# Two edits to the order of TensorE's work in a two-layer convolution kernel: sums moved ahead of a wait, and two waits exchanged

## The chip, the cores and the metric

The program runs on one core of one Trainium2 chip. The metric is the device time of one execution in microseconds (us), over a batch of 32 images. A core has TensorE (PE in the profile; its weight loads are listed apart as PEld), VectorE (DVE), ScalarE (ACT), GpSimd (POOL) and the queue of SyncE (SP), which issues nearly all the DMAs. Each engine has a sequencer of its own, which works through its instructions in order and stops at each wait for a semaphore.

## The reference, cut to what matters

```
x = x + L0_conv(_gn(x))       # group norm; 3x3 masked convolution 8->32, relu, 32->8
x = x + L1_conv(_gn(x))       # group norm; the rest of the kernel

# L1_conv, per image, 4 groups of 10 channels, 256 x 256 pixels:
h = gconv1x1(concat(x, grid), fc0_w, fc0_b)
for i in range(4):
    h1 = irfft2(modes of rfft2(h) mixed by sp_w1[i], sp_w2[i])   # 24 x 12 modes kept
    h2 = gconv1x1(h, w_w[i], w_b[i])
    h = h1 + h2
    if i < 3: h = gswish(h, betas[i])
h = gswish(gconv1x1(h, fc1_w, fc1_b), betas[3])   # 10 -> 128 channels per group
h = gconv1x1(h, fc2_w, fc2_b)                     # 128 -> 2 channels per group
```

x is (32, 8, 256, 256) in float32, and every product is made in float32. The transforms are matrix products with tables of sines and cosines.

## The kernel before, in words

One loop step is one image. Each engine runs an order written out by hand; nothing is planned by a program. VectorE, ScalarE and SyncE loop over 32 images, and TensorE over 8 turns of 4 images written out one after the other, so that its instructions are not the same ones from image to image. The stages of one image are:

1. The 3x3 convolution in 8 units (`conv1`, `conv2`; L514, L524), the last of which overlaps the column transform of the new x (`first_columns`, L545). `group_sum` (L499) is three tiny products that add up statistics over the partitions.
2. The modes of x. VectorE transposes the columns out of PSUM (L1047, semaphore `s_ft`). TensorE waits for that at L566 and runs 48 products over the rows (L574, semaphore `s_f`). VectorE scales the modes (L1059 to L1068) and makes two products with the spectral weights (L856, semaphore `s_pr`).
3. The sums of layer 0. `summed` (L590) adds the strips of the partitions with 16 small products a call. It is called for the constant term `accl` (a tile in `keep`, written once in the setup) for 4 groups, at L718 and L719, into PSUM bank 6. Then, behind a wait for `s_pr`, it is called for the two products of VectorE. All of them are one accumulation in bank 6. A float32 product is two MATMUL records in the profile, so the constant term stands there as 64 records in each image.
4. For each of four layers: `spin` (L597, products whose result is not used), `inverse_rows` (L615, L619), `pixels` (L697, L707) and, but for the last, the forward transform `columns` and `rows` (L636, L655) and `mode_sums`. VectorE prepares what `inverse_rows` reads (`mixed`, from L1080 on). ScalarE has the normalisation of the lifted image ahead of layer 0's copies (L829; it waits for a DMA of the rows that stage 1 stored), then copies half of the results of `inverse_rows` out of PSUM (L816), and applies the activation to each unit of pixels (L837, L839).
5. The fully connected part, 64 batches (m = 0 to 63) of two positions each, p = 2m and 2m + 1. `fc1(p)` is four products of 31 rows by 128 columns (L737, 8 records) into four PSUM banks. ScalarE applies the activation in two instructions (L844), over one bank and then over three, each of which counts `s_silu` up. `fc2(p)` (L748) brings the 128 channels back to 8 rows of output, two positions added in one bank, and VectorE adds that to the result (L1179, `s_fo`) and so frees the bank. In one batch TensorE's order is `fc1(2m)`, `fc1(2m+1)`, `fc2(2m-2)`, `fc2(2m-1)`. In front of `fc1(2m+1)` stand two waits: for the activation of both positions of the batch before (`s_silu`, L768) and for VectorE's sum of that batch's predecessor (`s_fo`, L770). The values waited for depend on the loop's register, so ahead of each such wait a sequencer instruction (ALU_OP) works out the value.

Of the kernel before, what the change touches and what calls it, by code (L numbers as in the profile page):

```python
# [12 lines left out]
G, SC, WID = 4, 2, 10  # L13
CH = G * WID
LAYERS = 4
KX, KY = 24, 12
# [138 lines left out]
def program(nc, nb, x, conv1_w, conv1_b, conv2_w, conv2_b, lift_t, lift_b, lift_g, mix_w, mix_b, spec_w, betas,  # L155
            fc1_w, fc1_b, fc2_w, fc2_b, fwd_row, turn_id, fwd_col, inv_row, inv_col, grid, gridf, gmean, signs, out):
    with ExitStack() as ctx:
# [40 lines left out]
        accl = keep[:, 0:480]  # L198
# [26 lines left out]
        PS = ctx.enter_context(nc.psum_tensor("PS", [128, 8, 512], F32))  # L225
# [23 lines left out]
        HEAD_MM2, HEAD_X1, HEAD_OUT, HEAD_FO = 2, 2, 1, 2  # L249
        FFP = PU * BLOCKS - G  # L250
        STATS_AT = 55
        BATCHES = FFP // 2
# [58 lines left out]
        def fc_bank(p, r):  # L311

            return 4 * (p % 2) + r if r else 4 * (p % 4 in (1, 2))

        def sum_bank(m):

            return 7 if m == BATCHES else fc_bank(2 * m, 0)
# [167 lines left out]
        def _(pe):  # L485
# [3 lines left out]
            for c in range(4):  # L489
                nc.tensor.matmul(PS[32 * c:32 * c + 32, 0, 0:NBLK * CH], liftt, mixw0, start=True, stop=True,  # L490
                                 tile_position=(0, 32 * c))
# [4 lines left out]
            def group_sum(n, r, at):  # L496
                pe.wait_ge(s_stin, at + (r + 1))
                for layout in range(3):
                    mm = nc.tensor.matmul(gnps[n][:, 2 * layout + r:2 * layout + r + 1], gm[:, layout, :], mv[:, 3 * r:3 * r + 1],  # L499
                                          start=True, stop=True)  # L500
                mm.then_inc(s_stps, 1)
# [3 lines left out]
            def image(i):  # L505
# [35 lines left out]
                def first_columns(half, b):  # L541

                    for j in (2 * half, 2 * half + 1):
                        for r in range(4):
                            mm = nc.tensor.matmul(PS[32 * j:32 * j + 24, r, 0:256], fcol[32 * r:32 * r + 32, 4 * (j % 2) + b, :],  # L545
                                                  turnx[32 * r:32 * r + 32, 8 * half:8 * half + 8, 4 * (j % 2) + b, :],
                                                  start=b == 0, stop=b == 3, tile_position=(32 * r, 32 * j))
                    return mm
# [14 lines left out]
                first_columns(1, 2)  # L563
                first_columns(1, 3).then_inc(s_x0, 1)
                group_sum(1, 1, i * 4 + 2)
                pe.wait_ge(s_ft, i * 7 + 1)  # L566
                pe.sem_inc(s_bank, 1)
                turned_x = rows_x.rearrange("p (c r f) -> p c r f", c=C, r=4)
                for r in range(4):
                    for t, (src, dst) in enumerate(((slice(0, 24), slice(0, 24)), (slice(12, 24), slice(0, 12)),  # L570
                                                    (slice(0, 12), slice(12, 24)))):
                        for g in range(G):
                            to = PS[32 * g:32 * g + KX, 5, 0:48].rearrange("p (c f) -> p c f", c=SC)
                            mm = nc.tensor.matmul(to[:, :, dst], rtab[:, 3 + r, t, :],  # L574
                                                  turned_x[:, 2 * g:2 * g + 2, r, src],
                                                  start=(r, t) == (0, 0), stop=(r, t) == (3, 2), tile_position=(0, 32 * g),
                                                  skip_group_check=True)
                mm.then_inc(s_f, 1)

                def summed(bank, g, pick, terms, first, last):  # L580

                    by = terms.rearrange("p (r o k s) -> p r o k s", r=2, o=WID, s=2)
                    for s in range(2):
                        begin, end = first and s == 0, last and s == 1
                        for t in range(2):
                            for back in range(2):
                                p = 64 * t + 32 * back
                                to = bass.AP(PS, 4096 * p + 512 * bank + 120 * g + KY * back,
                                             [[4096, 32], [-KY if back else KY, 2], [2 * KY, 5], [1, KY]])
                                mm = nc.tensor.matmul(to, sums[:, pick, :], by[:, :, t:WID:2, :, s], start=begin, stop=end,  # L590
                                                      tile_position=(0, p), skip_group_check=True)
                    return mm

                def spin(bank, count):

# [64 lines left out]
                def mode_sums(l):  # L660

                    done = i * PR + (SC + (l - 1) * WID)
                    for n in range(WID):
                        pe.wait_ge(s_pr, done + (n + 1))
                        for g in sorted({group_of(0, n), group_of(3, n)}):
                            strips = [a for a in range(4) if group_of(a, n) == g]
                            pick = 4 if len(strips) == 4 else 5 + strips[0] // 2
                            first = n == 0 or group_of(0, n - 1) < g and group_of(3, n - 1) < g
                            last = n == WID - 1 or group_of(0, n + 1) > g
                            mm = summed(1, g, pick, ring[n % 4], first, last)  # L670
                        mm.then_inc(s_sum, 1)
# [43 lines left out]
                        rows(lay, False)  # L715
                        rows(lay, True)

                for g in range(G):  # L718
                    summed(6, g, g, accl, g == 0, False)  # L719
                for n in range(SC):  # L720
                    pe.wait_ge(s_pr, i * PR + (n + 1))
                    for g in range(G):
                        mm = summed(6, g, g, prod[n], False, n == SC - 1)
                    mm.then_inc(s_sum, 1)
# [7 lines left out]
                def fc1(p):  # L732

                    u, kg = divmod(p, BLOCKS)
                    k, g = divmod(kg, G)
                    for r in range(4):
                        mm = nc.tensor.matmul(PS[:, fc_bank(p, r), :], f1w[32 * r:32 * r + 31, k, g, :],  # L737
                                              hmem[32 * r:32 * r + 31, g * PART + u * ROW2:g * PART + u * ROW2 + ROW2],
                                              start=True, stop=True, tile_position=(32 * r, 0))
                        if r in (0, 3):  # L740
                            mm.then_inc(s_fc1, 1)

                def fc2(p, bank, first):

                    u, kg = divmod(p, BLOCKS)
                    k, g = divmod(kg, G)
                    for c in range(4):
                        mm = nc.tensor.matmul(PS[32 * c:32 * c + 32, bank, :], f2w[:, k, g, :],  # L748
                                              act(p)[:, c, :],
                                              start=first, stop=not first, tile_position=(0, 32 * c))  # L750
                    return mm
# [4 lines left out]
                for m in range(BATCHES + 1):  # L756
                    if m < BATCHES:
                        if m:
                            pe.wait_ge(s_silu, i * (2 * FFP) + (4 * m - 1))
                        if m == STATS_AT:  # L760
                            group_sum(0, 0, i * 4 + 4)
                            pe.wait_ge(s_stin, i * 4 + 6)
                        if m == STATS_AT + 1:
                            group_sum(0, 1, i * 4 + 4)
                            pe.wait_ge(s_var, i * 2 + 3)
                        fc1(2 * m)
                        if m:
                            pe.wait_ge(s_silu, i * (2 * FFP) + 4 * m)  # L768
                        if m > 1:
                            pe.wait_ge(s_fo, i * BATCHES + (m - 1 + HEAD_FO))  # L770
                        fc1(2 * m + 1)
                    if m:
                        pe.wait_ge(s_silu, i * (2 * FFP) + (4 * m + (m < BATCHES)))
                        fc2(2 * m - 2, sum_bank(m), True)
                        fc2(2 * m - 1, sum_bank(m), False).then_inc(s_fc2, 1)

            if nb >= TURNS:
                with pe.Fori(0, nb // TURNS) as j:
                    for k in range(TURNS):
                        image(j * TURNS + k)  # L780
            for k in range(nb - nb % TURNS, nb):
                image(k)
# [500 lines left out]
```

## Time and profile before

| | us |
|---|---|
| median of 3 runs | 16871.61 |
| lowest, highest | 16854.23, 16873.06 |
| the profiled execution | 16896.35 |
| its span, first to last instruction | 16894.6 |
| TensorE busy | 15978.7 (95%) |
| ScalarE busy | 10807.5 (64%) |
| VectorE busy | 7427.4 (44%) |
| mean granted TensorE clock | 0.979 |

The profile tells of one execution. The share of busy time of TensorE is of its MATMUL records, which overlap each other, and so it isn't TensorE at its peak. In a timeline, a record "x8" is eight neighbouring instructions merged; its duration is from the first start to the last end. The square bracket is the time for which the engine was idle before, and what released it.

### The profile page before, as it was taken

To read this page: it belongs to the slowest core of one execution; us is meant where nothing else is said; L and a number is where in the kernel's file an instruction comes from. 1 tells how busy PE (TensorE), PEld (TensorE's weight loads), DVE (VectorE), ACT (ScalarE), POOL (GpSimd) and SP (SyncE) were. 2 spreads that over 40 slices of the span, in tenths; PEclk is the share of its full clock that TensorE was granted. 3 is DMA by queue.
4 is the path that set the end of the run, shared out by engine and by line. 5 is a ranking of instruction groups with operands and counts; after the bars stand their busy time and mean duration, and the time that the engine had idled before them with its cause. 6 is when DMAs were issued, how large, how long until landed. Compare 5 with 4: busy or idle time off the path is not lost.

```text
span 16894.6 us, 550984 instructions
## 1 busy us (share of the span) xinstructions
PE 15978.7 (95%) x240662; PEld 6755.8 (40%) x240662; DVE 7427.4 (44%) x9196; ACT 10807.5 (64%) x10372; POOL 66.5 (0%) x101
## 2 busy tenths in 40 slices
PE   4999999999999999999999999999999999999999
PEld 2344433344433444334444334443344433344333
DVE  4344543344434445434454334444344543345433
ACT  1765567755677655676556676557665567655667
POOL 0000000000000000000000000000000000000000
PEclk9999999999999999999999999999999999999999
DMA  1111111111111111111111111111111111111111
GB/s 45 43 34 43 39 40 43 34 46 39 38 46 38 40 39 42 39 46 34 43 39 40 43 37 43 38 42 40 43 37 42 38 40 44 34 43 38 40 43 35
DMA packets 512280, 679.95 MB, mean 40 GB/s; under 512 B 90930, under 2 KB 483338, under 8 KB 493718
## 3 DMA queue, kind: packets, MB, share of 16 engines
q1 hardware_dynamic: 507318, 642.77, 14.4%
q8 instruction: 1950, 31.95, 0.8%
q14 instruction: 604, 4.95, 0.1%
q10 hardware_dynamic: 2408, 0.28, 0.0%
HBM read 507.45 MB, written 135.27 MB: 38 GB/s over the span
## 4 chain that ended last, share of the span: by engine, by line
issue 76%; PE 22%; DVE 1%; ACT 0%; DVEq 0%; POOL 0%; DMA 0%; POOLq 0%; ACTq 0%; SPq 0%
PE PS L737 6%; PE PS L748 5%; PE PS L707 3%; PE PS L697 2%; PE PS L636 2%; PE PS L590 1%; PE PS L514 1%; PE PS L619 0%; PE PS L524 0%; PE PS L655 0%; ACT work L844 0%; PE PS L615 0%; POOL mv L1199 0%; DVEq L1120 0%; DVE work L1080 0%
## 5 line engine op out<-in xcount | busy, mean ns | idle before, releaser
L737 PE MATMUL PS<-hmem,fcw 31*128 31x512 f32 x32768 | 4479.7, 639 | 203.0 <-ACT work L844 57.3
L844 ACT ACTIVATE work<-PS 128x512 f32<-128x512 f32 (+1 forms) x4480 | 4231.5, 1028 | 477.8 <-PE PS L737 461.8
L737 PEld LDWEIGHTS PS<-hmem,fcw 31*128 31x128 f32 x32768 | 1301.3, 183 | 3321.2 <-ACT work L844 916.4
L837 ACT ACTIVATE hmem<-PS 128x2048 f32<-128x2048 f32 x1056 | 1983.1, 1878 | 758.6 <-PE PS L707 758.6
L1108 DVE STREAM_TRANSPOSE work<-hmem 128x2048 f32<-128x2048 f32 x864 | 1997.5, 2312 | 546.8 <-ACT hmem L837 502.9
L748 PE MATMUL PS<-work,fcw 128*32 128x512 f32 x17920 | 2192.8, 603 | 0.0
L1179 DVE SCALAR_TENSOR_TENSOR work<-PS,work 128x512 f32<-128x512 f32 x1056 | 730.7, 692 | 3143.1 <-PE PS L748 3143.1
L707 PEld LDWEIGHTS PS<-invc,gst 24*128 24x128 f32 x22528 | 1514.0, 330 | 1253.0 <-issue 1246.6
L844 ACT ACTIVATE gst<-PS 128x512 f32<-128x512 f32 (+1 forms) x2048 | 1994.0, 1037 | 1.5 <-PE PS L737 1.3
L707 PE MATMUL PS<-invc,gst 24*128 24x256 f32 x22528 | 1966.6, 463 | 1.6 <-issue 1.4
L816 ACT ACTIVATE gst<-PS 128x528 f32<-128x528 f32 (+1 forms) x384 | 201.0, 538 | 2634.4 <-PE PS L615 1601.0
L844 ACT ACTIVATE hmem<-PS 128x512 f32<-128x512 f32 (+1 forms) x1664 | 1613.1, 1021 | 141.6 <-PE PS L737 67.6
L1179 DVE SCALAR_TENSOR_TENSOR wspec<-PS,wspec 128x512 f32<-128x512 f32 x640 | 442.8, 692 | 1956.8 <-PE PS L748 1956.8
L697 PE MATMUL PS<-hmem,mix 30*32 30x512 f32 x33792 | 1236.8, 601 | 27.2 <-DVE gst L1102 21.4
L636 PE MATMUL PS<-work,fcol 32*24 32x512 f32 x30720 | 1168.8, 550 | 9.7 <-issue 9.0
L748 PEld LDWEIGHTS PS<-work,fcw 128*32 128x32 f32 x17920 | 460.4, 109 | 1566.0 <-issue 648.4
L748 PE MATMUL PS<-gst,fcw 128*32 128x512 f32 x8192 | 1066.2, 592 | 0.0
L590 PE MATMUL PS<-work,sums 128*32 128x120 f32 x22528 | 765.0, 295 | 192.9 <-DVE work L856 164.3
L748 PE MATMUL PS<-hmem,fcw 128*32 128x512 f32 x6656 | 886.4, 605 | 25.5 <-ACT gst L844 25.5
L824 ACT ACTIVATE hmem<-PS,c1b 128x1024 f32<-128x1024 f32 x256 | 285.3, 1114 | 855.8 <-PE PS L514 855.8
L514 PE MATMUL PS<-work,c1w 32*64 32x512 f32 (+1 forms) x12288 | 768.5, 610 | 29.9 <-issue 16.0
L590 PEld LDWEIGHTS PS<-work,sums 128*32 128x32 f32 x22528 | 680.0, 120 | 274.5 <-DVE work L856 232.8
(141 smaller groups left out, 10990.8 us busy)
## 6 DMA issues: line engine op xcount, KB each, us to landing
work<-in_x SPq DMA_DIRECT2D x1518, 128.0 KB, 2.5
wspec<-in_spec_w SPq DMA_DIRECT2D x768, 90.0 KB, 2.1
hmem<-x_d SPq DMA_DIRECT2D x128, 528.0 KB
x_d<-work SPq DMA_DIRECT2D x512, 128.0 KB, 2.9
wspec<-in_spec_w SPq DMA_DIRECT2D x768, 60.0 KB, 2.0
fcw<-fcw_d SPq DMA_DIRECT2D x32, 960.0 KB, 5.4
work<-x_d SPq DMA_DIRECT2D x384, 64.0 KB
wspec<-x_d SPq DMA_DIRECT2D x384, 64.0 KB
```

The costliest lines, as they stand in the source:

```text
L514: mm = nc.tensor.matmul(to[:, :, lo:hi], c1w[32 * r:32 * r + 32, dx, :], rows[32 * r:32 * r + 32, 2 * u:2 * u + 2, lo + dx - 1:hi + dx - 1 ...
L590: mm = nc.tensor.matmul(to, sums[:, pick, :], by[:, :, t:WID:2, :, s], start=begin, stop=end, tile_position=(0, p), skip_group_check=True)
L636: mm = nc.tensor.matmul(to, fcol[32 * r:32 * r + 32, b, :], part[32 * r:32 * r + 32, :, :, b, :], start=b == 0, stop=b == 7, tile_position ...
L697: nc.tensor.matmul(PS[32 * s:32 * s + 32, at + r, :], w, src, start=True, stop=True, tile_position=(32 * r, 32 * s))
L707: mm = nc.tensor.matmul(PS[:, at + r, y * W:y * W + W], gst[32 * r:32 * r + MODES, :, :, 2 * u + y].rearrange("p s o -> p (s o)"), invc[32 ...
L737: mm = nc.tensor.matmul(PS[:, fc_bank(p, r), :], f1w[32 * r:32 * r + 31, k, g, :], hmem[32 * r:32 * r + 31, g * PART + u * ROW2:g * PART + ...
L748: mm = nc.tensor.matmul(PS[32 * c:32 * c + 32, bank, :], f2w[:, k, g, :], act(p)[:, c, :], start=first, stop=not first, tile_position=(0, ...
L824: nc.scalar.activation(hid[u % 2][:, 0:1024], PS[:, bank:bank + 2, :].rearrange("p a b -> p (a b)"), ACT.Relu, bias=c1b[:, 0:1]).then_inc( ...
L837: nc.scalar.activation(unit(u), PS[:, at:at + 4, :], ACT.Silu).then_inc(s_hrow, 1)
L844: nc.scalar.activation(act(p)[:, strips, :], PS[:, bank:bank + (3 if rest else 1), :], ACT.Silu).then_inc(s_silu, 1)
L1108: V.transpose(to, unit(u)).then_inc(s_tr, 1)
L1179: V.scalar_tensor_tensor(rows, PS[:, sum_bank(m), :], f2b[:, 0:1] if nth == 0 else 0.0, rows, ALU.add, ALU.add).then_inc(s_fo, 1)
```

## The change

```
                 first_columns(1, 3).then_inc(s_x0, 1)
                 group_sum(1, 1, i * 4 + 2)
+                def summed(bank, g, pick, terms, first, last):
+                    ...            (the function as before, moved up)
+                for g in range(G):
+                    summed(6, g, g, accl, g == 0, False)
+
                 pe.wait_ge(s_ft, i * 7 + 1)
                 pe.sem_inc(s_bank, 1)
                 ...                (the 48 products of L574)
                 mm.then_inc(s_f, 1)
...
-                for g in range(G):
-                    summed(6, g, g, accl, g == 0, False)
                 for n in range(SC):
                     pe.wait_ge(s_pr, i * PR + (n + 1))
                     for g in range(G):
                         mm = summed(6, g, g, prod[n], False, n == SC - 1)
...
                         fc1(2 * m)
+                        if m > 1:
+                            pe.wait_ge(s_fo, i * BATCHES + (m - 1 + HEAD_FO))
                         if m:
                             pe.wait_ge(s_silu, i * (2 * FFP) + 4 * m)
-                        if m > 1:
-                            pe.wait_ge(s_fo, i * BATCHES + (m - 1 + HEAD_FO))
                         fc1(2 * m + 1)
```

The first edit moves the 32 products (64 records) of the constant term from behind the row products to the place between the last `group_sum` and the wait for VectorE's transpose. The second exchanges the two waits in front of `fc1(2m+1)`. No instruction of another engine is touched, and the number of instructions stays.

## Rows read from the trace of the kernel before

**Rows 1.** The page's busy times, and its granted clock in 40 slices.

```profile
PE 15978.7 (95%) x240662; PEld 6755.8 (40%) x240662; DVE 7427.4 (44%) x9196; ACT 10807.5 (64%) x10372; POOL 66.5 (0%) x101
...
PEclk9999999999999999999999999999999999999999
```

**Rows 2.** The page's costliest group: busy, mean ns, idle before and its releaser.

```profile
L737 PE MATMUL PS<-hmem,fcw 31*128 31x512 f32 x32768 | 4479.7, 639 | 203.0 <-ACT work L844 57.3
```

**Rows 3.** Timeline of weight loads in two batches (start us, us; idle before).

```profile
622.40 0.31 PEld L737 LDWEIGHTS PS<-hmem,fcw 31*128 31x128 f32 x8 [0.84 <-ACT work L844]
623.59 0.32 PEld L737 LDWEIGHTS PS<-hmem,fcw 31*128 31x128 f32 x8 [0.87 <-DVE wspec L1179]
...
626.51 0.31 PEld L737 LDWEIGHTS PS<-hmem,fcw 31*128 31x128 f32 x8 [0.84 <-ACT gst L844]
627.46 0.31 PEld L737 LDWEIGHTS PS<-hmem,fcw 31*128 31x128 f32 x8 [0.63 <-DVE wspec L1179]
...
630.38 0.31 PEld L737 LDWEIGHTS PS<-hmem,fcw 31*128 31x128 f32 x8 [0.84 <-ACT work L844]
```

**Rows 4.** Timeline of ScalarE in the same two batches.

```profile
621.52 1.95 ACT L844 ACTIVATE work<-PS 128x512 f32<-128x512 f32 x2
...
625.38 1.95 ACT L844 ACTIVATE gst<-PS 128x512 f32<-128x512 f32 x2
627.67 2.43 ACT L844 ACTIVATE work<-PS 128x512 f32<-128x512 f32 x3 [0.35 <-PE PS L737]
```

**Rows 5.** Timeline of VectorE in the same two batches.

```profile
622.54 0.69 DVE L1179 SCALAR_TENSOR_TENSOR wspec<-PS,wspec 128x512 f32<-128x512 f32 x1 [3.17 <-PE PS L748]
626.65 0.75 DVE L1179 SCALAR_TENSOR_TENSOR wspec<-PS,f2b,wspec 128x512 f32<-128x512 f32 x1 [3.43 <-PE PS L748]
```

**Rows 6.** Line L770: duration ns min/median/max of TensorE's sequencer instruction.

```profile
L770 PEldq ALU_OP  x1984: 32/32/32, 507.5 to 16881.7; - x199
```

**Rows 7.** Timeline of TensorE around the constant term, first image.

```profile
281.16 0.83 PE L499 MATMUL PS<-mv,gm 128*128 128x1 f32 x6
282.69 1.01 PE L574 MATMUL PS<-work,rtab 128*24 128x48 f32 x94 [0.70 <-DVE work L1047]
...
283.55 1.92 PE L590 MATMUL PS<-keep,sums 128*32 128x120 f32 x62
285.59 0.64 PE L590 MATMUL PS<-work,sums 128*32 128x120 f32 x16
```

**Rows 8.** Timeline of VectorE, the same stretch.

```profile
283.66 0.30 DVE L1056 TENSOR_SCALAR work<-flat,mv 128x48 f32<-128x48 f32 x1
284.11 0.24 DVE L1059 SCALAR_TENSOR_TENSOR work<-PS,mv,work 128x24 f32<-128x24 f32 x1 [0.15 <-PE PS L574]
...
284.88 1.23 DVE L856 TENSOR_TENSOR work<-keep,work 128x480 f32<-128x480 f32 x2
```

**Rows 9.** Timeline of ScalarE before layer 0's pixels, first image.

```profile
290.97 5.36 ACT L829 ACTIVATE hmem<-hmem,mv 128x2048 f32<-128x2048 f32 x2 [15.82 <-DMA hmem<-x_d]
296.24 0.59 ACT L816 ACTIVATE gst<-PS 128x528 f32<-128x528 f32 x1
```

**Rows 10.** Timeline of TensorE in the constant term of the eighth image.

```profile
3936.88 1.25 PE L590 MATMUL PS<-keep,sums 128*32 128x120 f32 x36
3941.32 1.61 PE L590 MATMUL PS<-keep,sums 128*32 128x120 f32 x25 [3.20 <-issue]
```

**Rows 11.** Waits of TensorE (total us, times, longest us).

```profile
PE PS L590 <- issue: 49.6, 29, 5.0
```

**Rows 12.** Stretches: length; busy of PE, PEld, DVE, ACT, POOL; PEclk; DMA.

```profile
3939.20:3942.60 3.40, 1.28 (x28) 1.23 (x32) 0.57 (x3) 0.00 (x0) 0.00 (x0) 0.75 0.41 117
...
7060.70:7101.60 40.90, 40.90 (x494) 17.39 (x491) 19.63 (x10) 19.11 (x12) 0.00 (x0) 0.50 0.11 25
...
7045.60:7576.20 530.60, 509.15 (x7538) 212.06 (x7526) 229.88 (x284) 337.68 (x324) 2.05 (x3) 0.96 0.15 40
6534.90:7045.60 510.70, 492.35 (x7548) 209.43 (x7539) 230.03 (x282) 337.57 (x324) 2.10 (x4) 0.99 0.16 41
```

More of the change, by code:

```diff
@@ L565, in image, with summed @@
                 group_sum(1, 1, i * 4 + 2)
+                def summed(bank, g, pick, terms, first, last):
+                    by = terms.rearrange("p (r o k s) -> p r o k s", r=2, o=WID, s=2)
+                    for s in range(2):
+                        begin, end = first and s == 0, last and s == 1
+                        for t in range(2):
+                            for back in range(2):
+                                p = 64 * t + 32 * back
+                                to = bass.AP(PS, 4096 * p + 512 * bank + 120 * g + KY * back,
+                                             [[4096, 32], [-KY if back else KY, 2], [2 * KY, 5], [1, KY]])
+                                mm = nc.tensor.matmul(to, sums[:, pick, :], by[:, :, t:WID:2, :, s], start=begin, stop=end,
+                                                      tile_position=(0, p), skip_group_check=True)
+                    return mm
+                for g in range(G):
+                    summed(6, g, g, accl, g == 0, False)
                 pe.wait_ge(s_ft, i * 7 + 1)
@@ L578, in image @@
                 mm.then_inc(s_f, 1)
[L580 to L592, printed above, removed]
                 def spin(bank, count):
@@ L716, in pixels @@
                         rows(lay, True)
-                for g in range(G):
-                    summed(6, g, g, accl, g == 0, False)
                 for n in range(SC):
@@ L766, in image @@
                         fc1(2 * m)
+                        if m > 1:
+                            pe.wait_ge(s_fo, i * BATCHES + (m - 1 + HEAD_FO))
                         if m:
                             pe.wait_ge(s_silu, i * (2 * FFP) + 4 * m)
-                        if m > 1:
-                            pe.wait_ge(s_fo, i * BATCHES + (m - 1 + HEAD_FO))
                         fc1(2 * m + 1)
```

## The prediction

> **What bounds the kernel now.** I read the busy times first: TensorE is busy 95% of the span, and every slice after the first has a 9 [rows 1]. The clock's digits are all 9 too, and yet the mean granted clock is 0.979: here and there it falls to its lower level. So what ends a stage is TensorE's own order, or a wait that TensorE sits in for a moment. The costliest group is the first product of the fully connected part, with 203 us of idle time in front of it over 32,768 records [rows 2]. That part is where the second edit works, so I read one pair of batches by engine.
>
> In the weight loads [rows 3] the group at 622.40 is `fc1(2m)` of a batch with odd m, and 623.59 is its `fc1(2m+1)`: 1.19 us later. In the even batch that follows, the same step takes from 626.51 to 627.46, 0.95 us. So the odd batch stalls by about 0.23 us and the even one runs at TensorE's own pace. ScalarE tells why: its pair of activations for the batch before ends at 621.52 + 1.95 = 623.47, and the weights load 0.12 us later [rows 4]. VectorE's sum had been done since 622.54 + 0.69 = 623.23 [rows 5]. The trace puts the stall down to VectorE only because that wait stands last in the order. In the even batch VectorE's sum ends at 627.40, after ScalarE's 627.33, and the load follows at 627.46, 0.06 us after it.
>
> A pair of batches takes 630.38 - 622.40 = 7.98 us [rows 3], and it closes as a cycle: the even batch's `fc1(2m)` releases ScalarE, which had been idle for 0.35 us [rows 4]; ScalarE works four instructions on and releases the odd batch's `fc1(2m+1)`; from there TensorE goes at its own pace to the next even `fc1(2m)`. Each hundredth that the odd release comes earlier is a hundredth off the pair.
>
> For the first edit I read TensorE around the constant term [rows 7]. It is idle 0.70 us in front of L574 (up to 282.69) and then runs the row products until 282.69 + 1.01 = 283.70. The constant term runs from 283.51 to 283.55 + 1.92 = 285.47, and the products of VectorE start at 285.59. All of the constant term lies beside VectorE's chain from L1059 to L856 [rows 8]. It costs 0.1 us at most today.
>
> **Part 1: the exchanged waits.** The value for the wait on `s_fo` is worked out by a sequencer instruction of 32 ns at L770, 1984 of them, 62 in each image [rows 6]. Before, it stands between ScalarE's release and the weight load, so the release is followed by this instruction and then by the load: 0.12 us. With the order exchanged, the load itself carries the wait for ScalarE. The nearest row of a load that carries the wait which ends last is the even one, 0.06 us by the rounded times [rows 3, 5]; over many batches of both kinds the difference is 0.07 us. I take 0.07; the ends are 0.03 (only the 32 ns of rows 6) and 0.12 (the whole lag of rows 3 and 4).
>
> For this VectorE has to be early enough: it leads by 623.47 - 623.23 = 0.24 us in the odd batch, and the value for ScalarE's wait, now behind the wait for VectorE, needs about 0.07. The lead holds in all odd batches. Odd m from 3 to 63 are 31 in each image; at m = 55 TensorE waits there for statistics until long after both releases, so 30 gain. 30 x 32 x 0.07 = **67 us** (29 to 115).
>
> In even batches the order now has VectorE's release first and ScalarE's behind it, while VectorE is the later one. Where its instruction adds the bias (0.75 us, one batch in three of the even ones) the load comes 0.07 later than 627.46; in the others VectorE ends at about the same time as ScalarE and the load moves by 0.01 or so. The product of 627.46 stands at TensorE's own pace to within 0.02, so up to 0.06 is lost there, 10 times an image. I cost that at nothing: it is behind the even `fc1(2m)` that starts ScalarE, and TensorE has 0.23 us of stall in the next odd batch to take it from, 0.16 after the gain. Were that cover gone, it would be 10 x 32 x 0.06 = 19 us.
>
> **Part 2: the moved sums.** 64 records leave the place behind L574 and stand in front of the wait at L566. They can't start before the last `group_sum`, whose weights are loaded by about 281.85. They take 1.92 + 0.04 us from first start to last end, and 1.74 from first to last start (four each 0.109). So the row products start at about 283.6 and not at 282.69: 0.9 us later, since only 0.70 of the idle time and the tail of `group_sum` cover them. VectorE was ready for L1059 at 283.66 + 0.30 and a sequencer step, about 284.06, and started at 284.11 [rows 8], so at most 0.1 is covered there. The products of VectorE, and the sums behind them, come **0.8 us** later per image. Ends: 0 and 0.95.
>
> Who pays that? The next thing that joins is ScalarE: in the first image its normalisation, released by a DMA, ends at 290.97 + 5.36 = 296.33, and its first copy of layer 0 begins right then [rows 9], though `inverse_rows` had delivered a microsecond before. TensorE's third step of `inverse_rows` waits for that copy. Where ScalarE is the later one, 0.8 us of delay disappears. The same stretch of all 32 images shows the first copy on the heels of the normalisation in 16. In 9 the slack is 0.9 us or more, so they pay nothing. Four have 0.1 to 0.6 and pay 1.7 us together. The other 19 have none.
>
> The second cover is the feed of instructions. TensorE waits for nothing but issue 29 times in L590, 49.6 us in all [rows 11]. In the eighth image it breaks off in the constant term at 3936.88 + 1.25 and goes on at 3941.32, after 3.20 us [rows 10]. In seven images such a break lies in the product sums and ends just after the lifted image has landed, so its end is set by a DMA and takes up the delay. That leaves 12 x 0.8 + 1.7 = 11 us; had the breaks covered nothing, 17. I take **15 us** (0 to 45: the upper end has the breaks inside the row products, in front of VectorE's chain instead of beside it, up to 1.9 us more in 16 images).
>
> **The clock.** The constant term used to fill the hole behind the row products. Now there are 285.59 - 283.70 = 1.9 us with no product in it in every image. In the eighth image a break of 3.20 us was followed by the lower clock: 0.75 as the mean of two stretches of 3.4 us, between its levels of 2.4 and 1.2 GHz [rows 12]. After a break of 1.1 us in the twelfth image there is no fall. 1.9 lies between. What a long fall costs is in the last rows: the fourteenth image has 40.9 us at 0.50 and takes 530.6 us, the thirteenth, without it, 510.7 [rows 12]; half of the time at half clock is lost.
>
> The Trainium skill, "TensorE: Matmul & The Clock Gate", section "HAM oscillation — how this bites in real kernels", says that a TensorE that waits too long between bursts is throttled again and begins the next burst cold. That speaks against this edit, and the eighth image agrees with it (0.75). By that rule each image would begin its product sums at half clock; it is the first rival below.
>
> On the other side, in images that wait for ScalarE before `inverse_rows`' third step, that wait gets 0.8 us shorter, and long falls begin there. I take the two as equal, with an uncertainty of some 30 us.
>
> **The sum.** -67 + 15 = -52 us. The profiled execution took 16896.35, so it would take 16844. It was 25 us above the median of the runs shown, 16871.61; from the median the forecast is 16871.6 - 52 = **16820 us**, 0.31% faster. Its own range is 16800 to 16840. Within 0.2% means within 34 us, about what this measurement can tell from no change.
>
> **The rivals.**
> - *The hole lowers the clock (slower).* Place: between the row products and the sums of VectorE's products. Price: 13 of 32 images have a long fall before the pixels of layer 0 today, with some 22 us at 0.50 in the mean, 11 us lost each. If ten of the other 19 get one, that is 110 us, and the time is 16871.6 - 52 + 110 = 16930. From 8 more falls on (52 + 34 = 86 us) the change is slower by over 0.2%. For it: 3.20 us of idle time did it in the eighth image. Against it: 1.9 is less, and dense products stand on both sides. Chance 0.09.
> - *The exchange gains nothing.* The value is worked out ahead in either order, or the lag of 0.12 is the signal's own. For it: ScalarE's and VectorE's signals might differ in lag. Against it: both kinds of release were seen with the same order of instructions. Then 16871.6 + 15 = 16887. Chance 0.12.
> - *The moved sums cost all they can.* Breaks of the feed fall in front of VectorE's chain: 16871.6 - 67 + 45 = 16850. Chance 0.15.
> - *The moved sums cost nothing and the clock falls less often.* The 0.8 us are covered and three long falls go, 33 us: 16871.6 - 67 - 33 = 16772. Chance 0.13.
>
> **How the numbers follow.** The forecast has 0.51. Faster by over 0.2%: the forecast and the last rival, 0.64. Within 0.2%: the second and third rival, 0.27. Slower: 0.09. The range goes from the last rival to near the second, 16770 to 16878.
>
> **What would show it.** In the odd batches the step between the two loads goes from 1.19 to 1.12 us, and the pair from 7.98 to 7.91; in the even ones it goes from 0.95 to at most 1.02, with no effect on the pair. The loads of L737 are put down to ScalarE in odd batches. Around the constant term no idle time is left in front of L574, which starts some 2.45 us after L499's first (1.53 before), and 1.9 us of idle stand in front of the product sums. Wrong would be: a pair that keeps 7.98, a first rival's clock below 0.975, or an L574 that starts no later than before.

## The result, and the profile after

The changed kernel takes 16786.8 us in the median of 9 runs (16768.2 to 16823.9), the kernel before in the same rounds 16854.2 (16836.3 to 16910.0). The ratio is 0.9957 with a 95% interval of 0.9944 to 0.9970, that is 73 us faster (51 to 94); forecast were 52. Of two kernels below, one execution each took about twice as long, at a mean clock of 0.47 and 0.62; medians and ratios leave these two out. The profiled execution took 16819.6 us with a span of 16817.8, 76.8 us less than the profiled one before.

I added up four stretches of each image over the 32 images, and with them the time that TensorE stood at its lower clock, from the same two traces. The first image is counted from 248 us on.

| stretch, sum of 32 images | us before | us after | lower clock before | after |
|---|---|---|---|---|
| convolution, to the end of `first_columns` | 1222.9 | 1217.4 | 23.6 | 11.3 |
| from there to the first pixels of layer 0 | 620.8 | 632.3 | 82.1 | 104.2 |
| the four layers | 6385.7 | 6370.8 | 467.4 | 407.9 |
| fully connected part, to the next convolution | 8417.2 | 8349.2 | 92.2 | 92.4 |

The fully connected part gives 68.0 us and the stretch with the moved sums takes 11.5. The layers, in which nothing was changed, give 14.9 with 59.5 us less at the lower clock, and the convolution 5.5. So 56.5 of the 76.8 us between the two traces stand in the two stretches that were changed, and 20.3 in stretches that were not.

The weight loads of two batches, in the timeline of the changed kernel (L738 is L737 of before):

```profile
621.01 0.31 PEld L738 LDWEIGHTS PS<-hmem,fcw 31*128 31x128 f32 x8 [0.84 <-ACT work L845]
622.05 0.31 PEld L738 LDWEIGHTS PS<-hmem,fcw 31*128 31x128 f32 x8 [0.72 <-ACT work L845]
...
624.98 0.31 PEld L738 LDWEIGHTS PS<-hmem,fcw 31*128 31x128 f32 x8 [0.84 <-ACT gst L845]
626.00 0.31 PEld L738 LDWEIGHTS PS<-hmem,fcw 31*128 31x128 f32 x8 [0.71 <-ACT gst L845]
...
628.92 0.31 PEld L738 LDWEIGHTS PS<-hmem,fcw 31*128 31x128 f32 x8 [0.84 <-ACT work L845]
```

The pair takes 628.92 - 621.01 = 7.91 us, where [rows 3] had 7.98. The odd step went from 1.19 to 1.04 us and the even one from 0.95 to 1.02. Both are now put down to ScalarE. Its timeline and VectorE's, of the same two batches:

```profile
622.17 1.94 ACT L845 ACTIVATE hmem<-PS 128x512 f32<-128x512 f32 x2 [0.17 <-PE PS L738]
624.00 1.95 ACT L845 ACTIVATE gst<-PS 128x512 f32<-128x512 f32 x2
626.13 3.77 ACT L845 ACTIVATE work<-PS 128x512 f32<-128x512 f32 x4 [0.19 <-PE PS L738]
```

```profile
621.15 0.69 DVE L1180 SCALAR_TENSOR_TENSOR wspec<-PS,wspec 128x512 f32<-128x512 f32 x1 [3.25 <-PE PS L749]
625.12 0.75 DVE L1180 SCALAR_TENSOR_TENSOR wspec<-PS,f2b,wspec 128x512 f32<-128x512 f32 x1 [3.27 <-PE PS L749]
```

ScalarE's idle time of 0.35 us once in a pair [rows 4] has become 0.17 and 0.19, one in each batch. In the even batch ScalarE ends at 624.00 + 1.95 = 625.95 and the load is at 626.00; VectorE had been done at 625.87. Before, VectorE was the last there.

TensorE around the constant term, first image (L576 is L590 of before, L591 is L574), and VectorE:

```profile
280.30 0.83 PE L499 MATMUL PS<-mv,gm 128*128 128x1 f32 x6
281.06 1.95 PE L576 MATMUL PS<-keep,sums 128*32 128x120 f32 x64
282.81 1.02 PE L591 MATMUL PS<-work,rtab 128*24 128x48 f32 x96
285.38 1.84 PE L576 MATMUL PS<-work,sums 128*32 128x120 f32 x60 [1.54 <-DVE work L857]
```

```profile
282.79 0.30 DVE L1057 TENSOR_SCALAR work<-flat,mv 128x48 f32<-128x48 f32 x1
283.89 0.24 DVE L1060 SCALAR_TENSOR_TENSOR work<-PS,mv,work 128x24 f32<-128x24 f32 x1 [0.80 <-PE PS L591]
```

Against L499's first record, L574/L591 started 1.53 us later before [rows 7] and starts 2.51 later now: 0.98 us of delay. The idle time in front of it is gone, and 1.54 us stand in front of the product sums. These start 5.08 us after L499's first record, before 4.43: 0.65 later. VectorE's first step now follows the row products by 0.06 us. Before, their records ended at 283.70 and the step began at 284.11 [rows 7, 8].

### The profile page after: what moved, and what is told of

The parts are those of the page before. It is cut to its first block, busy times and chain, and to the rows that moved or that the text cites. A ratio compares the mean times of both kernels' runs of the same rounds, so it can differ in the third digit from the quotient of the medians.

```text
span 16817.8 us, 550984 instructions
## 1 busy us (share of the span) xinstructions
PE 15928.5 (95%) x240662; PEld 6748.1 (40%) x240662; DVE 7425.9 (44%) x9196; ACT 10807.1 (64%) x10372; POOL 66.3 (0%) x101
## 4 chain that ended last, share of the span: by engine, by line
PE 89%; DVE 4%; issue 3%; ACT 1%; DVEq 1%; ACTq 1%; SPq 0%; DMA 0%
PE PS L738 25%; PE PS L749 22%; PE PS L710 11%; PE PS L700 10%; PE PS L639 7%; PE PS L576 5%; PE PS L514 4%; PE PS L622 2%; PE PS L524 2%; PE PS L658 1%; ACT work L845 1%; PE PS L618 1%; DVE work L857 1%; DVE work L1081 0%; DVEq L1121 0%
## 5 line engine op out<-in xcount | busy, mean ns | idle before, releaser
L738 PE MATMUL PS<-hmem,fcw 31*128 31x512 f32 x32768 | 4457.4, 641 | 153.3 <-ACT work L845 55.4
L738 PEld LDWEIGHTS PS<-hmem,fcw 31*128 31x128 f32 x32768 | 1294.0, 183 | 3260.3 <-ACT work L845 1615.6
L700 PE MATMUL PS<-hmem,mix 30*32 30x512 f32 x33792 | 1247.5, 605 | 38.5 <-DVE gst L1103 21.7
L576 PE MATMUL PS<-work,sums 128*32 128x120 f32 x22528 | 774.0, 298 | 228.0 <-DVE work L857 213.6
L576 PEld LDWEIGHTS PS<-work,sums 128*32 128x32 f32 x22528 | 688.8, 121 | 307.7 <-DVE work L857 282.4
```

What stands on the lines that cost most here:

```text
L700: nc.tensor.matmul(PS[32 * s:32 * s + 32, at + r, :], w, src, start=True, stop=True, tile_position=(32 * r, 32 * s))
```

## The experiments

Three groups of four kernels. Ratios are to the kernel before, run beside each group.

| kernel | median us | ratio, 95% interval | pair, us | to the first pixels, us | lower clock in all, us |
|---|---|---|---|---|---|
| waits_only | 16788.1 | 0.9945 (0.9932 to 0.9958) | 7.908 | 619.5 | 509 |
| odd_only | 16874.0 | 0.9995 (0.9985 to 1.0004) | 7.983 | 613.4 | 609 |
| even_only | 16876.8 | 1.0001 (0.9989 to 1.0014) | 7.984 | 615.0 | 660 |
| odd_three_more | 16860.5 | 0.9986 (0.9977 to 0.9994) | 7.987 | 611.9 | 632 |
| sums_only | 16883.9 | 1.0018 (1.0007 to 1.0030) | 7.983 | 637.9 | 557 |
| sums_twice | 16929.4 | 1.0054 (1.0040 to 1.0068) | 7.907 | 727.3 | 698 |
| odd_two_late | 16974.2 | 1.0078 (1.0064 to 1.0092) | 8.076 | 630.4 | 814 |
| both_one_late | 16872.8 | 1.0002 (0.9987 to 1.0017) | 7.983 | 613.9 | 569 |
| full_again | 16804.0 | 0.9949 (0.9927 to 0.9970) | 7.907 | 638.0 | 640 |
| waits_again | 16813.9 | 0.9950 (0.9932 to 0.9968) | 7.908 | 630.9 | 579 |
| hole_filled | 16748.1 | 0.9913 (0.9888 to 0.9938) | 7.908 | 617.7 | 442 |
| one_group_ahead | 16763.1 | 0.9933 (0.9909 to 0.9956) | 7.908 | 601.5 | 434 |

The last three columns are of the one profiled execution: the median length of a pair of batches, the sum of the second stretch of the table above, and all time at the lower clock, both counted from 248 us on. The kernel before has 7.983, 620.8 and 665 there, the changed one 7.908, 632.3 and 616.

**waits_only.** The kernel before with the exchange alone:

```
                         fc1(2 * m)
+                        if m > 1:
+                            pe.wait_ge(s_fo, ...)
                         if m:
                             pe.wait_ge(s_silu, ... + 4 * m)
-                        if m > 1:
-                            pe.wait_ge(s_fo, ...)
```

> Only the two waits are exchanged; the sums of the constant term stay behind the row products. Theory of the prediction: the whole gain is here, 30 odd batches x 32 images x 0.07 us = 67 us, 0.40%, and nothing is paid in layer 0, so the ratio to the kernel before is about 0.996 and the time is at or under that of the full change by about 12 us. Rival, the gain comes from elsewhere (the clock, or the moved sums): ratio 1.000 here. In the trace both theories of the loop below expect the pair of batches at 7.91 us where it was 7.98.

The pair is 7.908 us and the fully connected part 8347.7 us in sum, 69.4 less than before: the same as in the full change. The ratio is that of the full change within the intervals. The whole gain is in the exchange.

**odd_only.** The exchange under `if m % 2`.

> The waits are exchanged in batches with odd m only; even batches keep the wait for VectorE last; the sums stay in their old place. Theory A, of the prediction: only the odd release is on the cycle, the even batch runs at TensorE's own pace, so the whole 67 us come (ratio 0.996), and as the even batches with a bias lose nothing, it is at least as fast as with both exchanged. Theory B, from the trace after: there are two loops through ScalarE side by side, each with one release, odd and even, and both are 7.98 us long; if one keeps its lag of 0.11 us from ScalarE's signal to the weight load, the pair stays at 7.98 us and the ratio is 1.000.

The ratio is 0.9995 and the pair 7.983: nothing was gained. That refutes theory A, on which the prediction rested. The weight loads of this kernel show where the stall went:

```profile
610.52 0.31 PEld L737 LDWEIGHTS PS<-hmem,fcw 31*128 31x128 f32 x8 [0.84 <-ACT work L846]
611.47 0.32 PEld L737 LDWEIGHTS PS<-hmem,fcw 31*128 31x128 f32 x8 [0.64 <-ACT work L846]
...
614.40 0.31 PEld L737 LDWEIGHTS PS<-hmem,fcw 31*128 31x128 f32 x8 [0.84 <-ACT gst L846]
615.57 0.32 PEld L737 LDWEIGHTS PS<-hmem,fcw 31*128 31x128 f32 x8 [0.86 <-DVE wspec L1181]
...
618.50 0.31 PEld L737 LDWEIGHTS PS<-hmem,fcw 31*128 31x128 f32 x8 [0.84 <-ACT work L846]
```

The odd batch, with the new order (from 610.52), now steps 0.95 us, TensorE's own pace, and the even one 1.17. Before it was the other way round [rows 3]. The whole stall of the pair moved to the batch that kept the old order, and 618.50 - 610.52 = 7.98 stayed. All 896 even batches whose signals I followed have 0.113 or 0.114 us from ScalarE's signal to this load: that release holds the pair. ScalarE no longer holds most of the odd ones. They load 0.113 us after VectorE's signal, with the register instruction of ScalarE's wait in between.

**even_only.** The exchange under `if m % 2 == 0`.

> The waits are exchanged in batches with even m only; odd batches keep the old order; the sums stay in their old place. Theory A (one loop, by the odd release) and theory B (two loops) both expect no gain: the pair stays at 7.98 us, ratio 1.000. If the even release were the only one that counts, ratio 0.996. Theory A allows a loss of up to 19 us if the even batches' later load isn't covered.

Ratio 1.0001, pair 7.984. This alone fits both theories; beside odd_only it says that neither release is enough and both are needed.

**odd_three_more.** Behind both exchanged waits:

```
+                        for _ in range(3 if m % 2 else 0):
+                            pe.wait_ge(s_fo, i * BATCHES + (m - 1 + HEAD_FO))
```

> Both parities have the waits exchanged, and in odd batches the wait for VectorE's sum, long met, is repeated three times behind the wait for ScalarE; the sums stay in their old place. It measures the price of one wait with its register instruction behind the release. At 0.07 us each the load comes 0.04 + 3 x 0.07 = 0.25 us after ScalarE's signal instead of 0.11 before, so each pair is 0.14 us longer than before: 7.98 + 0.14 = 8.12 us, 30 x 32 x 0.14 = +134 us, ratio 1.008. If a met wait costs nothing there (the gain came from something else), ratio 0.996 as with the waits exchanged.

Neither came: 0.9986, and a pair of 7.987. The dose was not given as meant. The three waits have one value in common with the first one, so no register instruction was made for them. The trace shows two semaphore instructions of 51 ns for them ahead of the load, with ScalarE's wait on the load itself. They don't wait for ScalarE: in 882 of 928 odd batches the load comes 0.303 or 0.304 us after VectorE's signal, whether ScalarE's stands 0.15 or 0.21 us behind VectorE's. So VectorE's signal and what follows it hold this load, and the median lag of 0.09 from ScalarE's signal says nothing on the price of a register instruction. That the ratio is below 1 with a pair no shorter goes with the clock, 0.9845 in the median of the twelve runs against 0.981 in the kernel before.

**odd_two_late.** The dose again, with values that aren't in a register yet:

```
+                        if m % 2 and m > 2:
+                            pe.wait_ge(s_silu, i * (2 * FFP) + (4 * m - 2))
+                            pe.wait_ge(s_silu, i * (2 * FFP) + (4 * m - 6))
```

> Both parities have the waits exchanged, the sums are in their old place, and in odd batches two waits for lower values of ScalarE's own semaphore, long met but each with a register instruction of its own, stand behind the wait for ScalarE. (The three repeated waits of the earlier run had one value in common, and so no register instruction each; the trace shows them ahead of ScalarE's wait.) At 0.07 us each the load comes 0.04 + 0.14 = 0.18 us after the signal instead of 0.11 before, the pair takes 7.98 + 0.07 = 8.05 us, +67 us against the kernel before: ratio 1.004. If a register instruction behind the release costs nothing: 0.9945 as with the waits exchanged. By two loops it is no help that the even batches keep the short lag.

In the trace ScalarE's signal is followed by the odd load after 0.206 us in the median, against 0.042 with the exchange alone and 0.112 before: 0.08 us for each wait with its register instruction, where 0.07 were expected. The pair is 8.076 us, for 8.05 expected:

```profile
608.38 0.31 PEld L737 LDWEIGHTS PS<-hmem,fcw 31*128 31x128 f32 x8 [0.84 <-ACT work L847]
609.64 0.32 PEld L737 LDWEIGHTS PS<-hmem,fcw 31*128 31x128 f32 x8 [0.95 <-ACT work L847]
...
616.52 0.31 PEld L737 LDWEIGHTS PS<-hmem,fcw 31*128 31x128 f32 x8 [0.84 <-ACT work L847]
```

The fully connected part takes 8519.9 us, 102.7 more than before, or 0.61%, and the ratio is 1.0078, above the expected 1.004. The profiled execution was the slowest of the seven (17058.9 us, clock 0.975; the median clock is 0.982, as in the kernel before), so its 149 us more at the lower clock don't explain the rest of the ratio. That rest has no cause here.

**both_one_late.** One such wait, `s_silu` for 4m - 2, in both parities.

> Waits exchanged, sums in their old place, and in both parities one wait of that kind stands behind the wait for ScalarE. That brings back a lag of 0.11 us with the order of the two original waits reversed: pair at 7.98 us and ratio 1.000. If the gain was the order of the two semaphores itself (which one is looked at last) and not the register instruction between release and load, ratio 0.9945.

The lag is 0.113 us in both parities, the pair 7.983 and the ratio 1.0002. One long-met wait behind the release takes the whole gain back. So it is not a matter of which of the two semaphores is looked at last: what costs is a wait with its register instruction between the release and the load. In the trace before, that instruction starts 0.028 us after ScalarE's signal and the load 0.084 after its start. No kernel here has the register instruction without its wait, so how the price divides between the two isn't shown.

**sums_only.** The first edit alone.

> Only the sums of the constant term are moved ahead of the wait for the transposed columns; the two waits of the fully connected part stay as before. From the traces before and after: the row products start 0.99 us later, the product sums 0.65 us later, and over the 32 images the way from the last first_columns to the first pixels of layer 0 takes 11 us more, so the ratio is about 1.0007, no difference that five rounds can tell. Rival, the hole of 1.5 us in front of the product sums lets the clock fall: more time at half clock in the stretch up to the first pixels than 82 us, and a ratio over 1.002.

The stretch to the first pixels takes 17.1 us more than before in the profiled execution, and the timing says 1.0018, 30 us (12 to 51). The profiled execution was one of the fast ones (16842.6, against a median of 16883.9), so its lower-clock time of 557 us doesn't stand for the kernel. The mean granted clock was 0.980 in the median of the 11 runs, where the kernel before had 0.982 beside it. Of the rival's two signs one came: in the stretch to the first pixels 118 us are at the lower clock, where the kernel before has 82. The ratio is just under its 1.002. In all four kernels with the whole constant term ahead and the hole open, that lower clock is 104 to 143 us; in the eight with the term in its old place it is 58 to 103.

**sums_twice.** The full change with

```
-                for g in range(G):
-                    summed(6, g, g, accl, g == 0, False)
+                for _ in range(2):
+                    for g in range(G):
+                        summed(6, g, g, accl, g == 0, False)
```

> As the full change, but the sums of the constant term are made twice ahead of the wait (the second set starts the bank anew), so the output is the same and 64 more records stand in the way. One set takes 1.74 us from first to last start, and nothing covers the second. Theory 'the delay is paid but for what ScalarE's normalisation and the feed of instructions cover': product sums 0.65 + 1.74 = 2.4 us later than in the kernel before, of which two thirds to all are paid in the stretch to the pixels: 32 x 1.2 to 1.74 = 38 to 56 us more than the full change, so 0.997 to 1.000 against the kernel before where the full change had 0.9957. Rival, the delay is covered throughout: 0.996.

It cost far more than that: 1.0054 where the full change has 0.9957, some 163 us. The two profiled executions differ by 102, of which 95 are in the stretch to the pixels. An image without a break of the feed behaves as expected: 6.78 us from `first_columns` to the product sums, against 5.06 in the full change and 4.41 before. But the records stand elsewhere in the feed of instructions, and breaks now fall in front of VectorE's chain. In the tenth image:

```profile
4996.10 1.04 PE L592 MATMUL PS<-work,rtab 128*24 128x48 f32 x95
5002.76 0.23 PE L592 MATMUL PS<-work,rtab 128*24 128x24 f32 x1 [5.62 <-issue]
```

The waits of TensorE on issue, L592 being the row products there, and the same rows of the full change:

```profile
PE PS L592 <- issue: 56.2, 24, 5.6
```

```profile
PE PS L591 <- issue: 22.9, 14, 3.9
...
PE PS L576 <- issue: 14.4, 4, 3.6
```

Before, no break over 0.8 us stood in the row products; all 49.6 us were in the sums [rows 11].

**full_again and waits_again.** Both kernels beside each other.

> The full change once more, on the chip and in the rounds of waits_again, so that the two can be compared: ratio 0.9957 as before.

> Only the exchanged waits, once more. If the moved sums cost what the stretch to the first pixels shows (12 to 17 us over the batch), it is 0.1% faster than the full change, about 0.9948; if they cost 30 us, as the moved sums alone showed in their timing, 0.2%; if they cost nothing, the two are equal.

16804.0 and 16813.9 us, 0.9949 and 0.9950. The intervals are 0.4% wide, so the pair can't tell 0.1% from nothing. sums_only alone shows a cost in the timed whole, 12 to 51 us. In the stretch to the first pixels the two profiled executions have 638.0 and 630.9 us.

**hole_filled.** The full change with one product whose result is not used, in the hole:

```
+                spin(2, 1)
                 for n in range(SC):
                     pe.wait_ge(s_pr, i * PR + (n + 1))
```

> The full change, with one further product whose result is not used (two records of some 0.43 us) between the row products and the wait for VectorE's products, so that more than half of the 1.5 us hole is filled and nothing is delayed. Theory of the clock: if the hole costs clock, less time at half clock up to the first pixels and in them, and a time below the full change by 10 to 20 us, as with the exchanged waits alone. Rival, the cost is the 0.65 us of delay itself: same as the full change within 5 us.

It is the fastest kernel of all: 0.9913, and a median 56 us under that of the full change beside it, though the two intervals overlap a little (0.9938 and 0.9927). Its slowest run, 16787.8 us, is under that median. Expected were 10 to 20 us. Its timeline in the first image:

```profile
281.57 1.93 PE L576 MATMUL PS<-keep,sums 128*32 128x120 f32 x64
283.31 1.03 PE L591 MATMUL PS<-work,rtab 128*24 128x48 f32 x96
284.27 1.11 PE L600 MATMUL PS<-rtab,gm 128*128 128x504 f32 x2
285.89 0.31 PE L576 MATMUL PS<-work,sums 128*32 128x120 f32 x4 [0.50 <-DVE work L858]
```

The row products start 1.74 us after the sums and the product sums 2.58 after those, as without the filling, so nothing came earlier in an image without breaks. What differs is the clock. The views of the cores (span, mean granted clock) of full_again and of this kernel:

```profile
die 0 (median of its cores): 16821.0 us, clock 0.980
```

```profile
die 0 (median of its cores): 16746.3 us, clock 0.986
```

Its six runs had 0.983 to 0.988, the nine of full_again that count 0.979 to 0.986. In the profiled executions the four layers take 6314.1 us against 6373.5, with 287 us at the lower clock against 425, and the stretch to the first pixels 617.7 against 638.0, with 61 us against 116.

**one_group_ahead.** The exchange, one group of the constant term ahead of the wait and three in the old place.

> The exchanged waits, with the constant term of one group (16 of 64 records, 0.44 us) ahead of the wait and the other three behind the row products. One group fits in the 0.70 us that TensorE idles there, so the row products start when they did, the other three fill the hole, and nothing is delayed: equal to the exchanged waits alone, 0.9948, and the row products 1.5 us after the last first_columns. If any record put there delays the row products, it is nearer to the full change.

The row products stand where they did before, 1.50 us after `first_columns`, and 16 records lie in the idle time in front of them:

```profile
282.44 0.63 PE L576 MATMUL PS<-keep,sums 128*32 128x120 f32 x16
283.20 1.30 PE L590 MATMUL PS<-work,rtab 128*24 128x48 f32 x94
...
284.36 1.47 PE L576 MATMUL PS<-keep,sums 128*32 128x120 f32 x46
286.10 0.64 PE L576 MATMUL PS<-work,sums 128*32 128x120 f32 x16 [0.28 <-DVE work L858]
```

0.9933, against 0.9950 for the exchange alone beside it; the intervals overlap, so faster than that isn't shown. The stretch to the pixels is the shortest of all, 601.5 us, and the clock was 0.984 or above in five of the six runs that count.

## Why the prediction was right, and where it wasn't

**The exchange: the size was right, one step of its reason was wrong.** Forecast were 67 us and 7.91 us for the pair; the fully connected part gives 68.0 and 69.4 in two kernels, and the pair is 7.908. The price of 0.07 us is shown by both_one_late, which takes the gain back with one such wait, and by the lags of 0.112 and 0.042 us from ScalarE's signal to the load.

The step that failed is "I cost that at nothing: it is behind the even `fc1(2m)` that starts ScalarE". I took the even release as off the cycle, because the even batch ran at TensorE's own pace. There are two loops. One goes from the even `fc1(2m)` through ScalarE to the odd `fc1(2m+1)` and back by TensorE; the other from the odd `fc1(2m)` to the even `fc1(2m+1)`. Both were 7.98 us long. That the second was closed as well stands in a row of ScalarE between the first two of [rows 4]:

```profile
623.56 1.94 ACT L844 ACTIVATE hmem<-PS 128x512 f32<-128x512 f32 x2
```

ScalarE had ended at 623.47 and starts 1.16 us after the odd load of 622.40; it starts at 627.67, 1.16 after the even load of 626.51. So TensorE started it in both batches. And from 623.59 to 626.51 and from 627.46 to 630.38 TensorE takes the same 2.92 us. In two of three even batches, those without the bias, the load of `fc1(2m+1)` came 0.113 us after ScalarE's signal, as in the odd ones. A batch that shows no stall can still lie on a loop through another engine. By my theory odd_only had to gain 67 us, and it gained nothing.

The forecast survived for a reason that I hadn't seen. I expected the even load to be released by VectorE, with the register instruction of ScalarE's wait behind it. It is in the first even batch with both waits, m = 2, whose load comes 0.114 us after VectorE's signal. From then on the two batches of a pair are nearly equally long, so VectorE's signal comes earlier relative to the even load, and in the steady state ScalarE is last in both parities (0.042 us to the load in both; VectorE's signal 0.18 to 0.19 before it, 0.12 in the batches with the bias). The even batches pay nothing and gain as well. Of the forecast's marks, "in the odd batches 1.19 to 1.12" is wrong therefore (1.04), "in the even ones at most 1.02" is right.

**The moved sums: 15 forecast, 11.5 and 17 in the stretch, 30 in one timing.** The row products are 0.98 us later (0.9 forecast), the product sums 0.65 (0.8). The term that was off is the cover of VectorE's chain. I took it as at most 0.1; it is 0.33, in two parts. Before, the signal of the row products came only at 283.95, 0.23 us after their last record ended; now it comes 0.04 after. That the constant term's records, which then ran in between the last row products, held it up is likely and not shown. The other part is VectorE, which then began 0.15 us after that signal, and now 0.02 after it.

Breaks of the feed do fall into the row products now, as in the third rival. In the eighth image:

```profile
3910.30 0.79 PE L591 MATMUL PS<-work,rtab 128*24 128x48 f32 x70
3914.75 0.41 PE L591 MATMUL PS<-work,rtab 128*24 128x24 f32 x26 [3.65 <-issue]
3916.72 3.63 PE L576 MATMUL PS<-work,sums 128*32 128x120 f32 x68 [1.56 <-DVE work L857]
```

But they became fewer as well: 22.9 + 14.4 = 37.3 us on issue in the row products and the sums, 49.6 before. full_again and sums_only have 38.5 and 37.5, the two kernels with the exchange alone 57.4 and 58.7. In sums_twice they grew, and that kernel shows what the rival's mechanism can cost.

**The clock: taken as even, and up to the first pixels it wasn't.** The first rival put 110 us on the hole in front of the product sums, with the section "HAM oscillation — how this bites in real kernels" of the Trainium skill's page "TensorE: Matmul & The Clock Gate" beside it. By that section the array goes cold when it waits too long; the trace agrees for a break of 3.65 us (below). That every image would then begin its product sums at half clock, as the prediction has it, does not follow from the section, whose waits are longer than this hole, and did not happen.

What the hole did is seen image by image. I counted the images in which a fall of the clock begins after `first_columns` and no later than 4.5 us behind the first product sum: 7 in the kernel before, 13 in the changed one. In 19 images of the changed kernel the hole stands with no break of the feed ahead of it, or with one of 0.4 us; none of them has such a fall. The other 13 have a break of 0.5 to 3.9 us in the row products, ahead of the hole, and all of them have the fall. full_again and sums_only have 14 and 12 such images, the kernels with the constant term in its old place 4 to 9. In hole_filled there are 5: its eight images with a break of 0.6 to 1.2 us have none, where the changed kernel has a fall in all nine with a break of 0.5 to 1.1. So the first rival's mechanism is real where a break stands ahead of the hole, and the filling takes most of it away. Its price was too high: the 13 falls hold 58 us at the lower clock, 4.5 each and not 22, against 27 in the 7 of before. With half of the difference lost, that is some 15 us (an estimate); the prediction put the clock at nothing, with an uncertainty of 30.

The rest isn't explained. The layers had 60 us less at the lower clock in the changed kernel and 138 less in hole_filled than in full_again, and nothing ties that to the hole: odd_three_more, which fills no idle spot, had a clock of 0.9845 in the median where the kernel before had 0.981. A shift of the breaks of the feed by the few added instructions is a rival that no kernel here rules out. What one_group_ahead gains over the exchange alone isn't shown either, as their intervals overlap.

**The mean clock explains the spread.** Over the 72 runs of the kernel before in the experiments, clocks from 0.978 to 0.986, the time falls by 14 us for each 0.001 (correlation -0.93). 0.001 of the mean clock is 34 us at half clock, and about half of that is lost, in agreement with the two images of [rows 12]. The forecast's "uncertainty of some 30 us" is two such steps. The gap between the 52 us that were forecast and the 73 measured is within it, and so are the 20.3 us that the two traces have in unchanged stretches. The gain came out larger than forecast by the luck of the clock, as far as the traces show.

## What to carry to other kernels

Of several waits in front of an instruction, put the one that is met last at the end: a later wait and what the sequencer must work out for it, 0.07 to 0.08 us each here, stand behind the release. Before pricing such a lag, follow each loop of engines all the way round; a batch that shows no stall can still be on one, and shortening one of two equal loops gives nothing. Where independent work can be placed in one of two idle spots, compare them by what starts later behind each and by the falls of the clock behind each, image by image, and time that in many runs, since one execution doesn't tell 0.1%.

## What the runs showed of the hardware

- Waits with a value that is already in a register get no register instruction, and in the trace they stand ahead of a wait that stands before them in the program. In odd_three_more the load came 0.303 or 0.304 us after VectorE's signal in 882 of 928 odd batches, whatever the time of ScalarE's signal; with two waits that needed a register instruction each it came 0.206 us after ScalarE's (odd_two_late).
- The granted clock after a break of the feed. In the eighth image of the changed kernel, the 3.65 us of idle time up to 3914.75 are followed by nearly all of the time at the lower level (column PEclk, 0.54 and 0.50):

```profile
3914.80:3918.20 3.40, 1.84 (x58) 1.67 (x62) 2.27 (x8) 0.41 (x1) 0.00 (x0) 0.54 0.09 27
3918.20:3921.60 3.40, 3.40 (x76) 3.25 (x72) 0.00 (x0) 3.40 (x2) 0.00 (x0) 0.50 0.02 5
```

- TensorE's feed of instructions breaks off, for 5.6 us at most in these rows, at places that move with the number of instructions ahead of them: 24 times and 56.2 us in the row products of sums_twice, with 64 records more per image, against 14 times and 22.9 us in the full change.
- One further product per image (two records) whose result nobody reads, in a hole of 1.54 us, went with 5 images in place of 14 in which the clock fell around the product sums (hole_filled, full_again). The median clock was 0.9855 where it was 0.982, with 56 us less in the median; that the hole accounts for all of this isn't shown.
